# Linear attention: output products run in five runs of a chunk instead of eight

### What is the reference?

```python
def _L0_attn_ref(x, Wq, Wk, Wv, Wo, bo):
    h, dh = (HEADS, DIM_HEAD)                 # 64, 64
    q = (x @ Wq).reshape(b, s, h, dh)
    k = (x @ Wk).reshape(b, s, h, dh)
    v = (x @ Wv).reshape(b, s, h, dh)
    q = jax.nn.relu(q) * SCALE
    k = jax.nn.relu(k)
    kv = jnp.einsum('bsid,bsjd->bsdj', k, v)
    out = jnp.einsum('bsid,bsdj->bsij', q, kv)
    q_norm = jnp.einsum('bsid,bsd->bsi', q, k.sum(axis=2))
    out = out / (q_norm[..., None] + EPS)
    out = out.reshape(b, s, h * h)
    return out @ Wo + bo
```

### What does the change do?

TensorE makes the output products after groups 2, 5, 8, 11 and 15 of a chunk in place of after every second group. The runs are three groups and twelve rows, four times, and then four groups and sixteen rows. The instructions, their shapes and their number stay; the three bank pairs, the waits of `attend` and the order on VectorE and ScalarE stay too.

```diff
+RUN_ENDS = (2, 5, 8, 11, 15)
+
+
 def linear_attention(core):
...
             for g in range(NT):
                 attend(c, g)
-                if g % 2 == 1 and inside(c - 1, NLC):
-                    if g == 1 and inside(c - 2, NLC):
+                if g in RUN_ENDS and inside(c - 1, NLC):
+                    if g == RUN_ENDS[0] and inside(c - 2, NLC):
                         pe.wait_ge(y_added, c - 1)
-                    outputs(1 - k, 4 * (g - 1), 4 * (g + 1))
+                    first = max((r for r in RUN_ENDS if r < g), default=-1) + 1
+                    outputs(1 - k, 4 * first, 4 * (g + 1))
```

### What does the profiler show before the change?

How to read it: one execution, slowest core, us unless ns; L and a number is a source line. 1 busy time by engine, 2 the same in 40 slices (tenths; PEclk the granted TensorE clock), 3 DMA queues, 4 the chain that set the end, 5 groups by cost and what they waited for, 6 DMA issues and landing times. The chain is left out here.

```text
span 2817.7 us, 83388 instructions
## 1 busy us (share of the span) xinstructions
PE 2529.1 (90%) x32775; PEld 1908.3 (68%) x32775; DVE 1669.3 (59%) x4440; ACT 1262.2 (45%) x3736; POOL 635.6 (23%) x1439
## 2 busy tenths in 40 slices
PE   6999999989998999999999998883888888877988
PEld 4888888863446999999999996332555555543654
DVE  2677777747885444444444442563777777764954
ACT  2777777760002222222222233124666566633656
POOL 1666666630000000000000000003232222202630
PEclk7999999999999999999999999795999899997999
DMA  2111111125000000000000001001111111000000
GB/s 76 33 30 32 30 32 31 30 69 152 1 1 12 9 8 9 14 9 9 14 9 9 15 7 41 0 9 42 32 31 32 30 30 32 24 1 8 3 9 30
DMA packets 86900, 69.80 MB, mean 25 GB/s; under 512 B 4921, under 2 KB 84289, under 8 KB 85569
## 3 DMA queue, kind: packets, MB, share of 16 engines
q1 hardware_dynamic: 86592, 65.33, 7.6%
HBM read 56.92 MB, written 8.26 MB: 23 GB/s over the span
## 5 line engine op out<-in xcount | busy, mean ns | idle before, releaser
L965 ACT COPY a_v_sb<-banks 128x512 f32<-128x512 f32 x256 | 169.1, 661 | 546.5 <-PE banks L892 546.5
L981 DVE SCALAR_TENSOR_TENSOR a_q_sb<-banks,a_ks_sb 128x512 f32<-128x512 f32 x256 | 177.1, 692 | 267.0 <-PE banks L892 267.0
L892 PE MATMUL banks<-a_xnc_sb,xT_sb 128*64 128x128 f32 x4096 | 269.8, 274 | 7.3 <-DMA a_xnc_sb<-a_xn 6.8
L892 PE MATMUL banks<-a_xnc_sb,a_wv_sb 128*64 128x128 f32 x4096 | 268.7, 273 | 0.0
L935 PE MATMUL banks<-a_out_sb,a_wo_sb 64*128 64x128 f32 x4096 | 261.2, 278 | 0.9 <-DVE a_xc_sb L1002 0.9
L935 PEld LDWEIGHTS banks<-a_out_sb,a_wo_sb 64*128 64x128 f32 x4096 | 238.1, 188 | 9.2 <-DVE a_out_sb L991 1.0
L892 PEld LDWEIGHTS banks<-a_xnc_sb,xT_sb 128*64 128x64 f32 x4096 | 233.4, 137 | 9.9 <-issue 8.2
L892 PEld LDWEIGHTS banks<-a_xnc_sb,a_wv_sb 128*64 128x64 f32 x4096 | 233.9, 137 | 0.0
L1071 POOL COPY e_share_sb<-e_weight_sb 128x32 f32<-128x32 f32 (+1 forms) x8 | 1.6, 211 | 989.1 <-SPq L1026 921.9
L769 PE MATMUL banks<-a_xn_sb,a_wk_sb 128*64 128x512 f32 x1024 | 221.7, 596 | 2.4 <-PEq L96 2.4
L970 ACT ACTIVATE a_norm_sb<-banks,eps 128x8 f32<-128x8 f32 x256 | 68.5, 268 | 293.4 <-PE banks L926 293.4
(11 more groups left out here) (281 smaller groups left out, 5261.4 us busy)
## 6 DMA issues: line engine op xcount, KB each, us to landing
x_raw_sb<-ctx SPq DMA_DIRECT2D x128, 128.0 KB, 2.0
s_raw_sb<-ctx SPq DMA_DIRECT2D x128, 86.0 KB
s_raw_sb<-ctx SPq DMA_DIRECT2D x128, 42.5 KB
a_wo_sb<-a_wo SPq DMA_DIRECT2D x2, 2048.0 KB, 32.1
xT_sb<-xT SPq DMA_DIRECT2D x1, 2048.0 KB, 8.0
a_wk_sb<-a_wk SPq DMA_DIRECT2D x1, 2048.0 KB, 10.2
a_x<-xT_sb SPq DMA_DIRECT2D x1, 2048.0 KB, 14.7
a_xn<-a_xn_sb SPq DMA_DIRECT2D x1, 2048.0 KB, 8.1
```

The costliest lines, as they stand in the source:

```text
L892: last = pe.matmul(bank[r * LD:(r + 1) * LD, i * LN:(i + 1) * LN], w[:, h * LD:(h + 1) * LD], xnc[k][:, r, :], start=True, stop=True)
L965: act.copy(v[:, :, g * HB:(g + 1) * HB], v_bank[g % 2][:, :].rearrange("p (h n) -> p n h", n=LN)).then_inc(v_kept, 1)
L981: dve.scalar_tensor_tensor(q[:, :, g * HB:(g + 1) * HB], q_bank[g % 2][:, :].rearrange("p (h n) -> p n h", n=LN), 0.0, sums, ALU.max, ALU. ...
```

### How long did it take before?

| | |
|---|---|
| time, median of 3 runs | 2822.82 us (2821.09 to 2825.41) |
| profiled execution: time, span | 2819.5 us, 2817.7 us |
| PE busy over the span | 2529.1 us (90%) |
| L935 PE, x4096 | 261.2 us busy, idle before 0.9 us |
| L926 PE, x8192 | 150.4 us busy, idle before 16.4 us |
| L991 DVE, x256 | 163.1 us busy, 642 ns each |
| L987 DVE, x256 | 50.9 us busy, 199 ns each |
| L970 ACT, x256 | 68.5 us busy, 268 ns each |
| stretch 1374 to 1402 us (28 us, token and output products of one chunk) | PE busy 27.63, DVE 12.96, ACT 5.22 us, granted clock 1.00 |

### What happened to the run time?

Run time went up by 1.4%.

The changed kernel takes 2866.11 us (median of 5 runs, 2861.66 to 2868.57) against 2822.82 us. The medians are 43 us apart; the ratio estimated from the runs is 1.0141, 95% interval 1.0122 to 1.0160, which is 34 to 45 us. The kernel is slower. Its profiled execution has a span of 2866.8 us (before: 2817.7 us).

A forecast was written before the change was run, and what follows sets the result against it. The prediction took TensorE to bound the kernel where the change acts. Waits of 3.7 us a chunk add 56 us and fewer switches give back 16 us: 2823 + 56 - 16 = 2863 us, range 2852 to 2875 us.

The forecast's parts named there:

- TensorE bounds the stage: Where the change acts, TensorE's matmuls follow each other without a gap, while VectorE and ScalarE have slack.
- Fewer changes between the two kinds of product: On TensorE, three runs fewer in each of 15 chunks, about 0.35 us a run, give back 16 us.
- The forecast's own row: Profile row of output products alone on TensorE: 14.56 / 256 = 0.057 us a matmul, taken as 1.8 us for 32.
- The first run of a chunk is free, the other four wait 0.88 us each: A run's third group could start at 0.94 us but waits for a keep until 1.82: 3.5 us a chunk.
- this lag: Time from a VectorE keep to the TensorE matmul it releases, named as a less harmful error, without a size.
- The first chunk, which has no output products: Its profile rows were said to show the same wait for a keep without any output products between.
- The fourth group of the last run waits 0.2 us more: In a chunk's last run it needs the run's first group kept, at 2.49 us against 2.29 us.
- Nothing else on TensorE can fill the wait: The third group's wait of 0.88 us stands in the open, since TensorE works in order.
- The other side that was named: The third group finds its banks free, so only the switches count: 2807 us; chance of faster 0.04.

### Why was the prediction right?

The forecast was 2863 us, 40 us slower than before; the kernel takes 2866 us, 43 us slower. A run is here a row of groups of token products (`attend`) together with the output products that follow them.

The main cause of the measured outcome: with runs of three groups, the third group of a run needs the PSUM banks of the last group of the run before, and VectorE frees these only after it has inverted the first group of the new run, which TensorE has to make first. TensorE waits for it in the open, four times a chunk. A run of three with this wait takes 5.38 us, one without it 4.44 us, so a wait costs 0.94 us. With only VectorE's order changed, so that each group is kept right after its own inversion, the kernel took 2817.3 us in place of 2866.1, and the sixty waits after the first chunk (42.9 us of idle time) became fifteen (6.3 us). The same change of VectorE's order made to the kernel before, with its eight runs, gave 2823.4 us against 2825.5 us (ratio 0.9987, interval 0.9973 to 1.0001) and no shorter chunk, so the new order gains nothing that was resolved where no group waits. A run of three groups costs nothing extra either where its banks are free: with eight runs of which the first has three groups the kernel took 2824.0 us, and that run 4.44 us.

Point by point:

- TensorE bounds the stage: right. Its time from a chunk's first token product to the next projections grew from 24.62 to 27.52 us, and 15 times that is 43.5 us, the whole difference.
- Fewer changes between the two kinds of product give back 0.35 us for each of three runs a chunk, 16 us: right. The runs of one, two and three groups without waits take 1.72, 3.08 and 4.44 us, which is 0.36 us a run; three runs in 15 chunks are 16.2 us. The gain is there in the slower kernel too, under the waits. The forecast's own row gives 14.56 / 256 x 32 = 1.82 us for 32 output matmuls, and so 3.08 - 0.94 - 1.82 = 0.32 us a run; that it wrote about 0.35 brought it nearer to the measured 0.36 by rounding, a matter of 1.4 us in the sum.
- The first run of a chunk is free, the other four wait 0.88 us each: the place and the number are right, the size was a little small: 0.94 us. The keep did end 1.82 us after the run's start, as forecast, but the matmul that it releases starts 0.05 us after that, at 1.87 us, and the third group could have started at 0.93 to 0.94 us. The forecast had named this lag as an error that it left out. The Trainium skill, page "Perfetto Trace Analysis", section "DVE / Act Engine Instruction", has the profiler's end of such an instruction before its semaphore update has reached the other engines. The trace agrees: a keep that ends at 1348.62 us lets TensorE start at 1348.67.
- The first chunk, which has no output products, was taken to show the same wait: only in part. There the fourth group of a row waits, for the keep of that row's own first group: the keep ended at 904.08 us and TensorE, idle for 0.70 us, started at 904.14. It shows that a wait for a keep stands in the open, and not that of a third group for the run before.
- The fourth group of the last run waits 0.2 us more: right, two groups took 1.36 us there in place of 1.16.
- Nothing else on TensorE can fill the wait, since it works in order: right. During each 0.71 us of idle time 48 or 64 matmuls of output products stood behind the waiting group, with inputs written a chunk earlier, and none began. The Trainium skill, page "TensorE: Matmul & The Clock Gate", section "The mechanism", states that matmuls keep the order of the program in start and end. The trace agrees for the starts: no output product starts in these 0.71 us.
- The other side that was named, 2807 us if the banks were free, is, by the 0.36 us a run, what the change would have brought without its waits; no run had exactly that. With VectorE's order changed, five runs came to 2817.3 us, because the last run of four then waits 0.63 us for its own first group; with that run cut in two it was 2811.7 us.

The sum with the measured terms: waits of 4 x 0.94 + 0.20 = 3.96 us less 3 x 0.36 = 1.08 us for the runs is 2.88 us a chunk, 43.2 us in 15 chunks, on 2822.8 us: 2866.0 us. The 3 us that the forecast was short are the lag of each wait, 60 x 0.06 = 3.6 us, less 0.5 us for the runs.

### What carries over to other kernels?

When a round of buffers (three here) meets work that is cut into runs, write down for each buffer which instruction frees it and what stands ahead of that instruction on its own engine. A consumer that is software-pipelined by one step ("invert the next, then keep this") holds a run's last buffer until the next run begins, which did no harm here in runs of two groups and cost 0.94 us in each later run of three. Fewer switches had a fixed, small price to give back (0.36 us each); a single wait on the bounding engine (0.94 us) was worth more than two of them. So free a buffer before the next run starts, by keeping each group right after its own inversion, and cut a run so that no group in it needs a buffer that the same run has just filled: both together gave the fastest kernel here, 2811.7 us.

### What did the runs show of the hardware that was not expected?

- Keeping a group right after its inversion makes each keep slower on VectorE: 691 ns in place of 642, and it starts 0.23 us after the start of the inversion, where it started 0.12 us after the inversion that stood ahead of it before (that of another group). The order of the kernel before avoids both; why the keep itself takes longer is not shown. With eight runs it cost nothing that was measured (24.62 us a chunk either way), since VectorE has slack. In the last run of four groups it counts: by an estimate from these rows 0.11 + 0.05 = 0.16 us of the 0.63 us that the fourth group waits.
- TensorE's idle time understates its waits. Each wait shows as 0.71 us idle, while the next group starts 0.94 us later than it could: the idle time counts from the modelled end of the last matmul, and the next one would have started before that end. Distances from start to start gave the right cost.
- The clock played no part. TensorE's granted clock over the stage was 0.99 of full speed (2.4 GHz) in the changed kernel, although it now idles for 0.71 us four times a chunk. From 940 to 1700 us it was 1.00 in both kernels, and over the whole profiled execution 0.945 before and 0.946 after:

```profile
860.00:1790.00 930.00, 857.29 (x20509) 822.27 (x20506) 377.34 (x807) 239.31 (x515) 3.07 (x3) 0.99 0.04 12
```

The columns of that row of the windows view are the stretch, its length, the busy us of PE, PEld, DVE, ACT and POOL with their counts, the granted clock, the DMA share and GB/s.
